# First cross-attention: the last unit normalised behind its transposes, a GpSimd order exchanged, a weight split and three groups of score tiles moved

## The chip, the cores and the metric

One Trainium2 chip, all 8 cores, each running the same program on its own copy of the inputs; core c writes the output tokens 8a + c. The metric is the device time of the slowest core in microseconds (us), lower is better. The eight cores' spans lie close together, from 1363.8 to 1375.6 us in the profiled execution. A time counts as faster or slower here from 2% on.

## What is computed

A two-layer pre-norm decoder on x of 2048 tokens by 256 channels, with a context of 1601 tokens:

```
x = x + mamba(layernorm(x))                      # selective scan, 512 channels, 16 states
x = x + cross_attention_0(layernorm(x), ctx)     # 8 heads of 32; q from x, k and v from ctx, no output projection
x = x + fp8_linear(layernorm(x))                 # x and a 256x256 weight rounded to fp8 by their largest magnitude
x = x + self_attention(layernorm(x))             # causal, 16 heads of 64, relative position bias
x = x + cross_attention_1(layernorm(x), ctx)     # with an output projection
x = x + block_quantised_mlp(layernorm(x))        # hidden 1024, gelu
```

The change lies in cross_attention_0, and at the start of what follows the fp8 layer. An attention's output for a query is the sum over keys of exp(score - top) times value, divided by the sum of the exponentials (the denominator).

## The kernel before

The stages run one after another, each in a block that all engines leave together: mamba, `cross_attention_0`, `feed_forward_fp8`, `own_tokens` (layer norm and split into two fp16 parts of all tokens and of the core's own 256), `self_attention` (whose projection starts it), `cross_attention_1`, `feed_forward_block`. Up to the fp8 layer every core works on all 2048 tokens.

**`attend`** serves both cross-attentions. The work is cut into units of 512 queries by 4 heads: NU = 8 units in the first one (2 units of 256 queries in the second). A unit runs over NK = 13 tiles of 128 keys. In one step (v, k), TensorE's queue holds, in this order: the first two heads' scores for key tile k of unit b = v-1; items of place "first"; `weigh` (probabilities times V, two key tiles behind, into one PSUM bank that all 13 tiles of a unit accumulate in), if that tile is not the unit's first; items "values"; the other two heads' scores; `weigh`, if it was the unit's first tile; items "scores"; `add_up` (the denominators, by a matmul against ones, which leaves the same number on the 32 partitions of a head); items "end". ScalarE turns each score tile into exponentials (L1473). The scores are filled into PSUM places that have to be exponentiated before they are used again. For key tiles 1, 2, 5 and 7 GpSimd adds the probabilities up instead (`prob_sum`, L1591).

**Rough groups.** For unit v, while unit v-1 is being scored, TensorE also fills rough scores (one fp16 product) of 128 queries by a quarter of the keys, and VectorE takes their maximum (L1529, 128x2 from 128x800 or 802). A group is two such fills; there are 16 groups to a unit, and `FOURS_AT` says in which step and place each stands: place number 4k+0 is "first" of step k, +1 "values", +2 "scores", +3 "end". The fills use two pairs of PSUM banks in turn, so a fill waits until VectorE has reduced the fill before last. The first unit's rough scores have an arrangement of their own.

**End of a unit.** ScalarE copies the value sums (`keep_o`, L1443) and the denominators (`keep_den`, L1450) out of PSUM, VectorE takes the reciprocals in four parts of 128x128 (L1562) in steps 4 to 7 of v = unit + 2, GpSimd multiplies (`normalise`, L1572), TensorE transposes the result back to tokens by channels in four 128x128 pieces (item "turn", L1335), and VectorE adds it to X (L1540). For the last unit (v = NU+1 = 9) nothing else is left to do meanwhile.

**Spare work.** During the last unit the stage also prepares the fp8 layer, on VectorE in two lots: first the largest magnitude of the fp8 weight (L1711) and the moments of 12 of the 16 token tiles; then, after the reciprocals' steps of v = 8, scale and rounding of the weight (L1737 to L1750), the normalisation of the 12 tiles (L99) and their largest magnitude (L134), and behind these unit 6's turn item (L1540). GpSimd has the two steps between the lots, in `spare_pool`: the power -1/2 of the 12 variances (L126, `early_norm.on_pool`), which the normalisation waits for, and a reduction over the partitions (L1715, `fp8_weights.on_pool`), which the scale waits for. Both stand behind `normalise` of unit 6.

**`own_tokens`** is a `layernorm` with hooks. VectorE's order: variances of tiles 0 to 7 and 8 to 15, the hook "vector" before (here `weights.lo`, L2312, the low fp16 part of the first projection weights), normalise tiles 0 to 7 (L99), `keep_own` (copies the picked own tokens, L2342), their variance, normalise tiles 8 to 15 and the own ones, then ten subtractions (L211) that follow TensorE's transposes (L241) and ScalarE's copies (L253). `weights.lo` waits for `weights.hi` on ScalarE (L2308), which waits for the weights' DMA, issued at the stage's start. GpSimd computes the powers (L220).

Of the kernel before, what the change touches and what calls it, by code (L numbers as in the profile page):

```python
# [12 lines left out]
ALU = mybir.AluOpType  # L13
# [4 lines left out]
P = 128  # L18
# [958 lines left out]
HEADS, HD = 8, 32  # L977
# [162 lines left out]
def attend(nc, g, name, x, QS, KS, q_hi, k_hi, V, k_laid, queries, q_written, proj_t=None, proj_b=None,  # L1140
# [10 lines left out]
    with ExitStack() as ctx:  # L1151
# [28 lines left out]
        for b in range(NU):  # L1180
# [4 lines left out]
                summed_by[b, sum_blocks[b][0], h] = summed_by[b, sum_blocks[b][1], h]  # L1185
            summed_all.append(counted.value)
        ones = sb("ones", [P, HD])

        place = g.xnT[:, :, :].rearrange("p k t -> p (k t)")
        prob_sum = place[:, 0:HPC * GROUP].rearrange("p (h q) -> p h q", q=GROUP)  # L1190
# [20 lines left out]

        slots = {(v, k): {"first": [], "values": [], "scores": [], "end": []} for v in range(NU + 2) for k in range(NK)}
        PLACES = ("first", "values", "scores", "end")
        FOURS_AT, ROWS_AT = (-2, 0, 3, 6, 8, 10, 13, 15, 18, 22, 25, 30, 33, 36, 39, 42), 47

        def add_items(v, place, items):
            at = divmod(v * NK * len(PLACES) + place, len(PLACES))
# [93 lines left out]
        def _(pe):  # L1311
            def fill(v, item, n):
                out = pair_banks(n)

                if user_before[n] is not None:
                    pe.wait_ge(*release[user_before[n]])
                if item[0] == "chunk":
                    _, unit, pair, qt, c = item
                    q, half = units[unit]
                    c0, width = chunk_of(item)  # L1320
                    t = q * QT + qt
                    for h in range(2):
                        r = (2 * pair + h) * HD
                        mm = pe.matmul(out[:, h, 0:width], q_hi[r:r + HD, half, t * P:(t + 1) * P], k_hi[r:r + HD, half, c0:c0 + width],  # L1324
                                       start=True, stop=True)
                elif item[0] == "rows":
                    pe.wait_ge(top_ready, 2 * v + item[2] + 1)
                    for h in range(2):
                        for qt in range(QT):
                            mm = pe.matmul(out[ROWS:P, h, qt * P:(qt + 1) * P], top_parts[:, item[2], qt, h, :], g.identb[:, :],  # L1330
                                           start=True, stop=True)
                elif item[0] == "turn":
                    pe.wait_ge(o_ready, v - 1)
                    for qt in range(QT):
                        mm = pe.transpose(out[:, 0, qt * P:(qt + 1) * P], o_norm[:, v % 2, qt * P:(qt + 1) * P], g.ident[:, :])  # L1335
                else:
                    pe.wait_ge(o_ready, NU)
                    pe.wait_ge(*proj_loaded)
                    for qt in range(QT):
                        for half in range(HALVES):  # L1340
                            mm = pe.matmul(out[:, 0, qt * C:(qt + 1) * C], o_norm[:, half, qt * P:(qt + 1) * P],
                                           proj_t[:, half, :], start=(half == 0), stop=(half == HALVES - 1))
                mm.then_inc(filled, 1)
# [139 lines left out]
        def _(dve):  # L1483
# [19 lines left out]
            def take(v, item, n):  # L1503
                out = pair_banks(n)
                if is_copied(item):
                    return
                dve.wait_ge(filled, n + 1)
                if item[0] == "chunk":
                    _, unit, pair, qt, c = item
                    width = chunk_of(item)[1]  # L1510
                    if unit == 0:

                        group = pair * QT + qt
                        first, second, third = (copy_place(group * (CHUNKS - 1) + i) for i in range(CHUNKS - 1))
                        FOLDS = 3
                        dve.wait_ge(copied, copies_upto[n])
                        dve.tensor_tensor(second, second, third, ALU.max).then_inc(folded, 1)
                        dve.tensor_tensor(first, out[:, :, 0:width], first, ALU.max).then_inc(freed, 1)

                        dve.wait_ge(folded, FOLDS * group + 1)  # L1520
                        dve.wait_ge(*release[n])
                        dve.tensor_tensor(first, first, second, ALU.max).then_inc(folded, 1)
                        dve.wait_ge(folded, FOLDS * group + 2)
                        dve.tensor_tensor(second[:, :, 0:width // 2], first[:, :, 0:width // 2], first[:, :, width // 2:width],
                                          ALU.max).then_inc(folded, 1)
                        dve.wait_ge(folded, FOLDS * group + 3)
                        dve.tensor_reduce(tops[:, pair, qt, :, c], second[:, :, 0:width // 2], AX_X, ALU.max).then_inc(taken, 1)
                    else:
                        dve.tensor_reduce(tops[:, pair, qt, :, c], out[:, :, 0:width], AX_X, ALU.max).then_inc(freed, 1)  # L1529
                    if (qt, c) == (QT - 1, CHUNKS - 1):  # L1530
                        top(v, pair, n)
                elif item[0] == "rows":
                    q, half = units[v]
                    head = half * HPC + 2 * item[2]
                    dve.tensor_copy(QS[ROWS:P, head:head + 2, q * GROUP:(q + 1) * GROUP], out[ROWS:P, :, 0:GROUP]  # L1535
                                    ).then_inc(freed, 1)
                elif item[0] == "turn":
                    q, half = units[v - 2]
                    xt = x[:, q * QT:(q + 1) * QT, half * P:(half + 1) * P]
                    dve.tensor_tensor(xt, out[:, 0, 0:GROUP].rearrange("p (t c) -> p t c", c=P), xt, ALU.add).then_inc(freed, 1)  # L1540
                else:
                    dve.wait_ge(x_biased, 1)
                    dve.tensor_tensor(x[:, :, :], out[:, 0, 0:QT * C].rearrange("p (t c) -> p t c", c=C), x[:, :, :],
                                      ALU.add).then_inc(freed, 1)

            for v, k in phases:

                if proj_t is not None and (v, k) == (NU - 1, 4):
                    split_bias(dve)
                if v == NU:  # L1550

                    if k == 0 and proj_t is None:
                        dve.wait_ge(*release[out_at[NU - 3]])
                    for part in {0: spare[:1], END["rden"][-1] + 1: spare[1:]}.get(k, ()):
                        part(dve)
                if k in END["rden"] and v >= 2:

                    part, width = k - END["rden"][0], GROUP // len(END["rden"])
                    dve.wait_ge(den_kept, v - 1)
                    if part == 0 and v >= 3:  # L1560
                        dve.wait_ge(o_ready, v - 2)
                    dve.reciprocal(rden[:, part * width:(part + 1) * width], den[:, part * width:(part + 1) * width]  # L1562
                                   ).then_inc(rden_ready, 1)
                for n, item in enumerate(ring[v, k], begins[v, k]):
                    take(v, item, n)

        @block.gpsimd
        def _(pool):
# [25 lines left out]
            for b in range(NU):  # L1594
# [5 lines left out]
                    normalise(b - 1)  # L1600
                if spare_pool is not None and b == NU - 1:
                    spare_pool(pool)
            normalise(NU - 1)


def cross_attention_0(nc, g, w):

    with ExitStack() as ctx:
# [12 lines left out]
        g.fp8_weights = Fp8Weights(nc, g, w)  # L1621

        def spare_pool(pool):
            g.early_norm.on_pool(pool)
            g.fp8_weights.on_pool(pool)

        spare = [lambda dve, parts=parts: [part(dve) for part in parts]
                 for parts in zip(g.fp8_weights.on_vector(), g.early_norm.on_vector())]
# [696 lines left out]
def own_tokens(nc, g, w):  # L2325


    with ExitStack() as ctx:
        moments = g.early_norm.moments
        own_xn = ctx.enter_context(nc.sbuf_tensor("own_xn", [P, NO, C], F32))  # L2330
        raw = ctx.enter_context(nc.sbuf_tensor("own_raw", [P, 3, KC, P], F32))
        picked, x_kept = nc.alloc_semaphore("own_picked"), nc.alloc_semaphore("own_x_kept")
        weights = PairWeights(nc, "own", w, g.w_parts)

        def pick_on_tensor(pe):
            pick_own(g, pe, range(UNIT_TILES, NT)).then_inc(picked, 1)

        def keep_own(dve):
            for o in range(NO):
                if o == NO - 1:  # L2340
                    dve.wait_ge(picked, 1)
                dve.tensor_copy(g.x_own[:, o, :], g.own_bank[o][:, 0:C]).then_inc(x_kept, 1)  # L2342
            dve.wait_ge(x_kept, NO)

        layernorm(nc, g, "own_ln", g.X, g.xn, g.xnT_hi, lambda sp: weights.load(sp, 0, 0, raw[:, :, :, :]), None,
                  {"tensor": pick_on_tensor, "scalar": lambda act: weights.hi(act, 0, 0, raw[:, :, :, :]),
                   "vector": lambda dve: weights.lo(dve, 0, 0, raw[:, :, :, :])},
                  None, g.xnT_lo, moments=moments, known=EarlyNorm.TILES, own=(g.x_own, own_xn, keep_own, g.xnT_own_hi, g.xnT_own_lo))


# [523 lines left out]
```

## Time and profile before

| what | us |
|---|---|
| time before, median of 2 runs | 1391.87 (1382.53 and 1401.21) |
| the profiled execution, whole | 1377.39 |
| its slowest core's span | 1375.6 |
| spans of its eight cores | 1363.8 to 1375.6 |
| first exponential of the first cross-attention, slowest core | 597.4 after the span's start |
| from a unit's first exponential to the next unit's, units 1 to 6 | 44.1 |
| the stage's last instruction ends | 954.35 |

The table's positions are microseconds after the start of the slowest core's span. A busy engine is not necessarily the one that sets the time: what an engine waited for, and what came next on it, has to be read around the edit.

### The profile page before, as it was taken

How to read it: one execution, taken by the hardware profiler on the slowest of the kernel's cores; microseconds unless marked ns; L12 is line 12 of the kernel's file. 1: busy time of each engine (PE TensorE's matmuls, PEld its weight loads, DVE VectorE, ACT ScalarE, POOL GpSimd, SP SyncE). 2: the span in 40 equal slices, each digit the busy share in tenths (PEclk: the TensorE clock that was granted, in tenths of full speed). 3: DMA queues.
4: the chain of work that ended last, by engine and by line, in shares of the span. 5: the costliest groups of instructions: out<-in, count | busy, mean ns of one | idle time of the engine just before them, and what ended most of it. 6: DMA issues, size and time to landing. Idle time of an engine off the chain costs nothing. (4 is left out here: it accounts for less than half of the span.)

```text
span 1375.6 us, 22870 instructions; the slowest of 8 cores (1363.8 to 1375.6 us)
## 1 busy us (share of the span) xinstructions
PE 1137.4 (83%) x8842; PEld 512.4 (37%) x8842; DVE 1077.9 (78%) x1431; ACT 835.3 (61%) x1445; POOL 636.7 (46%) x409
## 2 busy tenths in 40 slices
PE   5799789789868589569999999995479999997495
PEld 2323132223213125213323333231357777775162
DVE  5889999999998975677888888856866676665784
ACT  4577667758756624546666666682247766664373
POOL 1889989999999952113442334431400000001102
PEclk9778778778768667669999999997689999999597
DMA  6343542544537224900000000000111020001600
GB/s 177 78 112 97 131 123 79 137 107 107 140 85 179 82 64 102 198 1 1 2 1 2 1 2 1 2 2 10 21 39 36 13 81 9 9 6 24 160 3 8
DMA packets 52006, 83.60 MB, mean 61 GB/s; under 512 B 10568, under 2 KB 31706, under 8 KB 51898
## 3 DMA queue, kind: packets, MB, share of 16 engines
q1 hardware_dynamic: 49802, 82.13, 24.0%
q8 instruction: 70, 1.15, 0.4%
q10 hardware_dynamic: 2096, 0.01, 0.1%
q14 instruction: 38, 0.31, 0.1%
HBM read 60.19 MB, written 6.20 MB: 48 GB/s over the span
## 5 line engine op out<-in xcount | busy, mean ns | idle before, releaser
L1473 ACT ACTIVATE xa_att_probs<-psum 128x512 f32<-128x512 f32 (+1 forms) x468 | 256.3, 597 | 139.9 <-PE psum L1370 137.7
L788 DVE TENSOR_TENSOR_SCAN ssm_h<-psum,ssm_state,ssm_dbx 128x512 f32<-128x512 f32 x256 | 307.5, 1265 | 24.1 <-ACT psum L669 9.0
L556 POOL TENSOR_TENSOR ssm_dbx<-ssm_u,ssm_rows 128x1024 f32<-128x1024 f32 x128 | 299.0, 2359 | 16.5 <-DVE ssm_h L788 11.9
L1529 DVE TENSOR_REDUCE xa_att_tops<-psum 128x2 f32<-128x802 f32 (+1 forms) x240 | 225.1, 984 | 48.0 <-PE psum L1324 47.8
L906 PE MATMUL psum<-ssm_h,ssm_sum_states 128*64 128x512 f32 x512 | 182.6, 803 | 70.9 <-DVE ssm_h L797 67.0
L669 ACT ACTIVATE psum<-ssm_delta,ssm_a_neg 128x512 f32<-128x512 f32 x256 | 171.8, 686 | 81.9 <-DVE ssm_h L788 81.1
L1370 PE MATMUL psum<-xa_qs,xa_ks 128*32 128x512 f16 (+1 forms) x2040 | 159.4, 370 | 9.7 <-DVE xa_qs L1535 4.3
L1591 POOL TENSOR_TENSOR xnT<-xa_att_probs 128x512 f32<-128x512 f32 x32 | 39.7, 1273 | 195.2 <-ACT xa_att_probs L1473 195.2
L564 POOL TENSOR_TENSOR ssm_h<-ssm_h,ssm_rows 128x1024 f32<-128x1024 f32 (+1 forms) x64 | 120.4, 1882 | 4.0 <-ACT ssm_state L682 4.0
L906 PEld LDWEIGHTS psum<-ssm_h,ssm_sum_states 128*64 128x64 f32 x512 | 40.4, 164 | 201.5 <-issue 90.8
L1382 PE MATMUL psum<-xa_att_probs,xa_v 128*32 128x512 f32 (+1 forms) x832 | 111.6, 598 | 0.0
L1370 PEld LDWEIGHTS psum<-xa_qs,xa_ks 128*32 128x32 f16 (+1 forms) x2040 | 52.5, 96 | 140.3 <-ACT xa_att_probs L1473 98.4
L2720 DVE TENSOR_REDUCE sa_neg_top<-psum 128x1 f32<-128x1024 f32 x48 | 58.8, 1225 | 51.1 <-PE psum L2601 51.1
L1392 PE MATMUL psum<-xa_att_probs,xa_att_ones 128*32 128x512 f32 (+2 forms) x792 | 95.3, 544 | 0.2 <-ACT xnT L1450 0.2
L1591 POOL TENSOR_TENSOR xnT<-xnT,xa_att_probs 128x512 f32<-128x512 f32 x60 | 75.0, 1282 | 43.0 <-ACT xa_att_probs L1473 43.0
L797 DVE TENSOR_TENSOR ssm_h<-ssm_h,psum 128x1024 f32<-128x1024 f32 (+1 forms) x64 | 91.6, 1432 | 0.9 <-ACT ssm_state L682 0.9
L868 PE MATMUL psum<-xnT,ssm_w_in 128*128 128x512 f32 x128 | 76.2, 740 | 10.3 <-DVE ssm_xi L765 9.4
L1324 PE MATMUL psum<-xa_k_hi,xa_q_hi 32*128 32x400 f16 (+2 forms) x512 | 63.1, 367 | 24.8 <-DVE xa_att_tops L1529 10.2
L874 PE MATMUL psum<-ssm_xi,ssm_w_x 128*128 128x512 f32 (+1 forms) x136 | 76.9, 718 | 3.1 <-ACT ssm_gate L624 3.1
L2566 POOL TENSOR_TENSOR sa_lift<-sa_common,sa_neg_top 128x4 f32<-128x4 f32 x8 | 1.6, 200 | 160.9 <-DVE sa_common L2735 160.9
L2458 DVE SCALAR_TENSOR_TENSOR sa_ks<-psum,sa_ks 64x512 f16<-64x512 f32 x64 | 44.0, 688 | 28.2 <-ACT sa_ks L2442 26.4
L677 ACT COPY psum<-ssm_rows 128x512 f32<-128x512 f32 x64 | 37.4, 584 | 42.8 <-DVE ssm_h L797 42.7
(288 smaller groups left out, 1830.1 us busy)
## 6 DMA issues: line engine op xcount, KB each, us to landing
ssm_rows<-ssm_bc_rows SPq DMA_DIRECT2D x128, 256.0 KB, 4.0
ssm_delta<-early SPq DMA_DIRECT2D x28, 256.0 KB, 4.1
ssm_u<-early SPq DMA_DIRECT2D x28, 256.0 KB, 5.6
xa_qs<-xa_q_scratch SPq DMA_DIRECT2D x12, 256.0 KB, 11.2
xa_ks<-xa_k_scratch SPq DMA_DIRECT2D x3, 800.5 KB
xa_ks<-context_keys_scratch SPq DMA_DIRECT2D x3, 800.5 KB, 10.8
X<-in_x SPq DMA_DIRECT2D x4, 512.0 KB, 9.5
early<-in_ctx_t SPq DMA_DIRECT2D x2, 800.5 KB, 6.4
```

Of the source, the lines that this page charges most:

```text
L556: pool.tensor_tensor(dbx[:, s % 2, i:i + 2, :], u[:, half, i:i + 2, :], rows[:, s % ROWS, 0:1, :].to_broadcast([P, 2, W]), ALU.mult).then_ ...
L564: pool.tensor_tensor(h[:, s % HS, ND - mine:ND, :], h[:, s % HS, ND - mine:ND, :], rows[:, s % ROWS, 1:2, :].to_broadcast([P, mine, W]), A ...
L669: act.activation(da_bank[at % DA][:, :], delta[:, half, i, :], ACT.Exp, scale=a_neg[:, half * ND + i, pair:pair + 1]).then_inc(da_ready, 1)
L788: dve.tensor_tensor_scan(h[:, s % HS, i, :], da_bank[(s * ND + i) % DA][:, :], dbx[:, s % 2, i, :], state[:, at:at + 1], ALU.mult, ALU.add ...
L797: dve.tensor_tensor(h[:, s % HS, 0:mine, :], h[:, s % HS, 0:mine, :], c_bank[:, :].rearrange("p (o t) -> p o t", o=1).to_broadcast([P, min ...
L906: mm = pe.matmul(y_bank[i // PACK][i % PACK * HALF:(i % PACK + 1) * HALF, :], sum_states[:, :], h[:, s % HS, i, :], start=(pair == 0), sto ...
L1370: mm = pe.matmul(place[r0:r1, j * GROUP:(j + 1) * GROUP], KS[:, head, k * P + r0:k * P + r1], QS[:, head, q * GROUP:(q + 1) * GROUP], star ...
L1382: mm = pe.matmul(o_bank[h * HD:(h + 1) * HD, 0:GROUP], V[0:rows, k, hd:hd + HD], probs[0:rows, slot, h, :], start=(k == 0), stop=(k == NK ...
L1392: mm = pe.matmul(den_bank[h * HD:(h + 1) * HD, 0:GROUP], ones[0:rows, :], probs[0:rows, slot, h, :], start=(k == 0), stop=(k == NK - 1 and ...
L1473: act.activation(probs[0:rows, at % PROBS, i * TOGETHER:(i + 1) * TOGETHER, :].rearrange("p h q -> p (h q)"), score_place(n)[0:rows, :], A ...
L1529: dve.tensor_reduce(tops[:, pair, qt, :, c], out[:, :, 0:width], AX_X, ALU.max).then_inc(freed, 1)
L1591: pool.tensor_tensor(prob_sum[:, h, :], before, probs[:, (b * NK + k) % PROBS, h, :], ALU.add).then_inc(summed, 1)
```

## The change

There are five edits.

1. In `attend`, for the first cross-attention's last unit only: no reciprocals in steps 4 to 7 and no `normalise`. TensorE transposes the denominators (4 pieces, into the second bank of the pair) and the unnormalised sums (4 pieces, first bank). VectorE takes the reciprocal of one column per head (128x16), multiplies the transposed sums by it into the place of `rden` (128x512, the 16 numbers spread over 32 columns each), and adds the product to X. The denominators and sums are as before copied out by ScalarE.
2. In `spare_pool` the two steps of GpSimd change places.
3. In `own_tokens`, `weights.lo` moves from ahead of the normalisation of tiles 0 to 7 to the start of `keep_own`, behind it.
4. Three entries of `FOURS_AT` change: group 4 from 8 to 9, group 6 from 13 to 12, group 10 from 25 to 26.
5. One tile of 128x16 and one semaphore are added.

```diff
-        FOURS_AT, ROWS_AT = (-2, 0, 3, 6, 8, 10, 13, 15, 18, 22, 25, 30, 33, 36, 39, 42), 47
+        FOURS_AT, ROWS_AT = (-2, 0, 3, 6, 9, 10, 12, 15, 18, 22, 26, 30, 33, 36, 39, 42), 47
...
                 elif item[0] == "turn":
-                    pe.wait_ge(o_ready, v - 1)
+                    if v == NU + 1:
+                        pe.wait_ge(den_kept, NU)
+                        pe.wait_ge(o_kept, NU)
+                        for qt in range(QT):
+                            pe.transpose(out[:, 1, qt * P:(qt + 1) * P], den[:, qt * P:(qt + 1) * P], g.ident[:, :])
+                    else:
+                        pe.wait_ge(o_ready, v - 1)
                     for qt in range(QT):
                         mm = pe.transpose(out[:, 0, qt * P:(qt + 1) * P], o_norm[:, v % 2, qt * P:(qt + 1) * P], g.ident[:, :])
...
-                    dve.tensor_tensor(xt, out[:, 0, 0:GROUP].rearrange("p (t c) -> p t c", c=P), xt, ALU.add).then_inc(freed, 1)
+                    turned = out[:, 0, 0:GROUP].rearrange("p (t c) -> p t c", c=P)
+                    if v == NU + 1:
+                        dve.reciprocal(rden_turned[:, :], out[:, 1, 0:GROUP].rearrange("p (n d) -> p n d", d=HD)[:, :, 0]
+                                       ).then_inc(share_step, 1)
+                        dve.wait_ge(share_step, 1)
+                        dve.wait_ge(o_ready, NU - 1)
+                        dve.tensor_tensor(rden.rearrange("p (n d) -> p n d", d=HD), out[:, 0, 0:GROUP].rearrange("p (n d) -> p n d", d=HD),
+                                          rden_turned[:, :].rearrange("p (n o) -> p n o", o=1).to_broadcast([P, QT * HPC, HD]),
+                                          ALU.mult).then_inc(share_step, 1)
+                        dve.wait_ge(share_step, 2)
+                        turned = rden.rearrange("p (t c) -> p t c", c=P)
+                    dve.tensor_tensor(xt, turned, xt, ALU.add).then_inc(freed, 1)
...
-                if k in END["rden"] and v >= 2:
+                if k in END["rden"] and v >= 2 and (v <= NU or proj_t is not None):
...
-            normalise(NU - 1)
+            if proj_t is not None:
+                normalise(NU - 1)
...
         def spare_pool(pool):
+            g.fp8_weights.on_pool(pool)
             g.early_norm.on_pool(pool)
-            g.fp8_weights.on_pool(pool)
...
         def keep_own(dve):
+            weights.lo(dve, 0, 0, raw[:, :, :, :])
...
-                  {"tensor": pick_on_tensor, "scalar": lambda act: weights.hi(act, 0, 0, raw[:, :, :, :]),
-                   "vector": lambda dve: weights.lo(dve, 0, 0, raw[:, :, :, :])},
+                  {"tensor": pick_on_tensor, "scalar": lambda act: weights.hi(act, 0, 0, raw[:, :, :, :])},
```

## Rows read from the trace of the kernel before

**Rows 1.** The page: its span, and busy time with share and instructions.

```profile
span 1375.6 us, 22870 instructions; the slowest of 8 cores (1363.8 to 1375.6 us)
PE 1137.4 (83%) x8842; PEld 512.4 (37%) x8842; DVE 1077.9 (78%) x1431; ACT 835.3 (61%) x1445; POOL 636.7 (46%) x409
```

**Rows 2.** Windows: stretch, length, busy PE, PEld, DVE, ACT, POOL, granted clock, DMA.

```profile
774.50:818.70 44.20, 41.94 (x478) 13.28 (x472) 37.43 (x46) 29.08 (x55) 16.14 (x13) 1.00 0.01 2
```

**Rows 3.** Timeline, stage's end: start, busy, engine, line, operation, count, [idle before, releaser].

```profile
927.69 2.29 POOL L126 TENSOR_TENSOR early_rstd<-early_vareps,mhalf 128x12 f32<-128x12 f32 x1
...
935.60 0.38 POOL L1715 PARTITION_ALL_REDUCE early<-early  x1 [5.63 <-issue]
...
936.01 0.15 DVE L1737 TENSOR_SCALAR early<-early 128x1 f32<-128x1 f32 x1 [18.85 <-POOL early L1715]
...
939.68 3.97 DVE L99 TENSOR_SCALAR xn<-X,early_meanvar,early_rstd 128x256 f32<-128x256 f32 x12
...
943.36 0.59 ACT L1450 COPY xnT<-psum 128x512 f32<-128x512 f32 x1 [1.13 <-PE psum L1399]
943.68 3.35 DVE L134 TENSOR_REDUCE early_amax<-xn 128x1 f32<-128x3072 f32 x1
...
947.66 3.38 DVE L1562 RECIPROCAL xnT<-xnT 128x128 f32<-128x128 f32 x4
951.13 1.26 POOL L1572 TENSOR_TENSOR xnT<-xnT 128x512 f32<-128x512 f32 x1 [15.15 <-DVE xnT L1562]
...
953.66 0.69 DVE L1540 TENSOR_TENSOR X<-psum,X 128x512 f32<-128x512 f32 x1 [2.62 <-PE psum L1335]
```

**Rows 4.** Timeline: a turn in mid-stage at full clock, and a one-column reciprocal.

```profile
900.80 0.65 PE L1335 MATMUL psum<-ident,xnT 128*128 128x128 f32 x4
...
901.49 0.69 DVE L1540 TENSOR_TENSOR X<-psum,X 128x512 f32<-128x512 f32 x1 [0.17 <-PE psum L1335]
...
936.20 0.16 DVE L1738 RECIPROCAL early<-early 128x1 f32<-128x1 f32 x1
```

**Rows 5.** Timeline, next stage: GpSimd's power alone and beside VectorE's normalisation.

```profile
956.71 0.74 POOL L220 TENSOR_TENSOR early_rstd<-early_vareps,mhalf 128x2 f32<-128x2 f32 x1 [4.33 <-DVE early_vareps L185]
...
957.62 0.73 DVE L99 TENSOR_SCALAR xn<-X,early_meanvar,early_rstd 128x256 f32<-128x256 f32 x2
957.79 0.79 POOL L220 TENSOR_TENSOR early_rstd<-early_vareps,mhalf 128x2 f32<-128x2 f32 x1 [0.33 <-DVE early_vareps L185]
```

**Rows 6.** Timeline of `own_tokens`, around the moved split.

```profile
995.20 3.43 POOL L220 TENSOR_TENSOR early_rstd<-early_vareps,mhalf 128x8 f32<-128x8 f32 x2 [1.54 <-DVE early_vareps L185]
...
1000.71 0.96 DVE L2312 SCALAR_TENSOR_TENSOR w_parts<-own_raw,w_parts 128x768 f16<-128x768 f32 x1 [3.80 <-ACT w_parts L2308]
1001.59 2.67 DVE L99 TENSOR_SCALAR xn<-X,early_meanvar,early_rstd 128x256 f32<-128x256 f32 x8
...
1004.17 0.75 DVE L2342 COPY x_own<-psum 128x256 f32<-128x256 f32 x2
```

**Rows 7.** Timeline, steps 2 to 4 of a unit in mid-stage, groups 5 to 7.

```profile
784.94 1.89 DVE L1529 TENSOR_REDUCE xa_att_tops<-psum 128x2 f32<-128x800 f32 x2 [0.33 <-PE psum L1324]
...
787.62 3.69 DVE L1529 TENSOR_REDUCE xa_att_tops<-psum 128x2 f32<-128x800 f32 x4 [0.79 <-PE psum L1324]
...
788.67 0.34 PE L1324 MATMUL psum<-xa_k_hi,xa_q_hi 32*128 32x400 f16 x2 [0.54 <-DVE xa_att_tops L1529]
...
789.57 0.34 PE L1324 MATMUL psum<-xa_k_hi,xa_q_hi 32*128 32x400 f16 x2 [0.56 <-DVE xa_att_tops L1529]
...
790.29 1.09 ACT L1473 ACTIVATE xa_att_probs<-psum 128x512 f32<-128x512 f32 x2 [1.24 <-PE psum L1370]
```

**Rows 8.** Windows, columns as in rows 2: the granted clock from stage to stage.

```profile
947.00:988.00 41.00, 13.54 (x62) 8.69 (x63) 33.43 (x70) 8.26 (x12) 12.96 (x20) 0.50 0.10 18
...
1001.60:1015.20 13.60, 8.18 (x36) 7.41 (x36) 12.92 (x35) 5.33 (x10) 0.92 (x1) 0.50 0.01 1
1015.20:1060.00 44.80, 43.30 (x478) 31.69 (x479) 29.89 (x47) 33.16 (x58) 0.00 (x0) 1.00 0.19 54
```

More of the change, by code:

```diff
@@ L1187, in attend @@
         ones = sb("ones", [P, HD])
+        rden_turned, share_step = sb("rden_turned", [P, QT * HPC]), sem("share_step")
         place = g.xnT[:, :, :].rearrange("p k t -> p (k t)")
```

## The prediction

> **What bounds the kernel now.** I read the page first [rows 1]. TensorE is busy 83% and VectorE 78% of the span: no engine bounds the whole, and each edit has to be read where it stands. The stages are closed by a common end, so time won inside one moves everything behind it by as much.
>
> The windows view of one unit of scores [rows 2] shows TensorE busy 41.94 of 44.20 us. The middle of the first cross-attention is therefore TensorE's, with about 2.3 us to spare per unit, half of it at one place: the two fills of group 7, before which TensorE stood 0.54 and 0.56 us until VectorE had reduced the fills before them [rows 7].
>
> The timeline of the stage's end [rows 3] shows another bound. ScalarE has the last denominators at 943.36 + 0.59 = 943.95. The stage ends at 953.66 + 0.69 = 954.35. In between TensorE is idle and VectorE is the bound: it waited 18.85 us for GpSimd's reduction, until 936.01, then ran without a pause through weight rounding, normalisation and largest magnitude, and only at 947.66 came to the last reciprocals. Behind these follow GpSimd's multiplication, the turn, the addition.
>
> The timeline of the own-token stage [rows 6] shows VectorE idle for 3.80 us before the low part of the weights, with eight normalisations queued behind it whose inputs were there.
>
> **Edit 1, last unit turned.** Removed from the path: four reciprocals, 3.38 us; GpSimd's multiplication, 951.13 + 1.26 = 952.39; the turn from there to 953.66, 1.27 us [rows 3]. In mid-stage, at full clock, a turn takes 901.49 - 900.80 = 0.69 us [rows 4]. Added: four more transposes, at most another 0.65 us. They need only ScalarE's copies, so they run beside VectorE's spare work: 943.95 + 0.1 for the hop + 0.69 + 0.65 = 945.4. The clock is still the full one then, since its fall came at 947.0 [rows 8], after TensorE had stood from about 943.4. At half clock each turn would take twice that, and the last transpose would end near 946.5.
>
> On VectorE a 128x16 reciprocal is added. One column took 0.16 us [rows 4], 128 columns 3.38 / 4 = 0.85, so 16 take about 0.25. The multiplication from PSUM, 128x512, has no row of its own; the nearest is the addition of the same size from PSUM, 0.69 [rows 4]. Its upper end is 0.98, what half of the 1.89 us for two 800-wide reductions gives [rows 7], should the spread operand be slower. I take 0.69, the same size. The addition stays at 0.69. With two hops of 0.03 that is 1.7 us.
>
> **Edit 2, GpSimd's order.** The reduction's result reached VectorE at 936.01, and the power before it had ended at 929.98: 6.03 us, of which 5.63 were an idle start [rows 3]. Put first, it begins at 927.69 and delivers at 933.7, so VectorE's chain starts 2.3 us earlier. The power then ends at 936.0. The normalisation needs it at 939.68 - 2.3 = 937.4: 1.4 us of cover. If the cover is gone, each microsecond late is one on the chain. VectorE's chain is free for the last unit at 947.66 - 2.3 = 945.4, beside TensorE's 945.4. Without edit 2, edit 1 would wait for VectorE until 947.7.
>
> Edits 1 and 2 together: the stage ends at 945.4 + 1.7 = 947.1 in place of 954.35, **7.2 us** less; 6.1 with the transposes at half clock, 0.3 less with the slower multiplication.
>
> GpSimd's power would now run beside VectorE's rounding of the weight. In the next stage a power took 0.74 us alone and 0.79 beside a normalisation [rows 5], so 2.29 would become 2.4 and stay covered. The Trainium skill, GPSIMD Engine Reference, section Specifications, says that GpSimd shares its SBUF interfaces with VectorE and contends with instructions in a two-port mode or with two SBUF inputs. If the power stood until the rounding was done, it would end 2.3 us too late, which is a rival below.
>
> **Edit 3, the weights' low part.** The first of the two powers is ready near 995.20 + 3.43 / 2 = 996.9 [rows 6]. The eight normalisations, 2.67 us, then run from 997.0 to 999.6 inside the 3.80 us of waiting. The split runs as before from 1000.71 to 1001.67, because it waits for ScalarE and a DMA, which stay. The own-token copies follow at 1001.67 and not at 1004.17: **2.5 us**. Queued behind the wait now are copies, own moments and the second eight normalisations, as far behind it as they can be. TensorE's first four transposed banks come earlier too. The last ten subtractions follow with the same spacing. Range: 0 if something I don't see holds the stage, 3.0 if TensorE's second half runs faster.
>
> **Edit 4, the groups.** Group 4, from 8 to 9: in step 2 the `weigh` is that of a unit's first key tile, which stands behind the second scores, so "first" and "values" are adjacent there. Nothing changes: 0. Group 6, from 13 to 12, is filled before the `weigh` of step 3 and not behind it. VectorE, idle 0.79 us before it [rows 7], gets it at about 786.9, when it has finished group 5 (784.94 + 1.89). TensorE pays with a wait of about 0.5 us for the bank of the second fill, but then the two waits at group 7 shrink to about 0.3 in sum. Worked through, the next scores can start 0.7 us earlier; ScalarE, which still has two exponentials of step 3 to do, lets 0.5 of it through to the exponentials that began at 790.29. Behind that TensorE is the bound, so 0.5 us stays. Group 10, from 25 to 26, only changes the order in a stretch where TensorE has no gap: 0. There are seven units with such groups (units 1 to 7 are roughed out beside 0 to 6): 7 x 0.5 = **3.5 us**. Bounds: both waits vanish, 7 x 1.1 = 7.7 gained; or the new wait of 0.5 comes on top, 3.5 lost. The second cross-attention has one such unit of half size; I count 0, within 0.5 either way.
>
> **Sum.** 7.2 + 2.5 + 3.5 = 13.2 us. On the profiled execution: 1377.4 - 13.2 = 1364.2. That execution lies 14.5 us under the median of the two runs and 5 under the lower one. The three together average 1387.0, and I set the forecast on that: 1387.0 - 13.2 = 1374, which is 0.95% less; against the median itself it would be 1378.7.
>
> **Rivals.** (a) *The groups give nothing*, or lose up to 3.5: the new wait before group 6's second fill takes what group 7's gave. For it: group 6 lies in TensorE's way before scores and `weigh`. Against it: VectorE's 0.79 us of idleness. The gain is 9.7 to 6.2, on 1387.0 that is 1377 to 1381.
>
> (b) *The power comes late*: shared access, or a second idle start of 5.6 us for an ordinary instruction behind the reduction. The latter ends it at 933.7 + 5.6 + 2.3 = 941.6, 4.2 after its due time, so edits 1 and 2 give 3.0; the former gives 4.9. Against it: rows 5 and, for the idle start, that the multiplication at 951.13 came at once (though it had had time). Time 1376 to 1378.
>
> (c) *The clock stays at half past the own-token stage*, the rival for slower. The granted clock fell at 947.0 and was back at 988.0, and fell again at 1001.6 and was back at 1015.2, just before the projection, where TensorE is busy 43.30 of 44.80 us at full clock [rows 8]. The fall at 1001.6 came with TensorE's pause before the first transposes. Edit 3 rearranges these pauses. If the second stretch became like the first, 41 us long, and fell in TensorE's pause between the two batches of transposes, near 994 in the new order of things, it would last until 1035. The projection, which began soon after 1015.2, would begin near 1003 and have 32 us of it, and lose half of these, 16 us. It decides from 26 us of overlap on, where the 13.2 are gone. Time 1387 + 3 = 1390, just slower than before. For it: such stretches exist. Against: TensorE works before the projection as it did.
>
> (d) *More than worked out*: both waits at group 7 go, 7.7 in place of 3.5: 1370.
>
> (e) *The change doesn't do what it says* in edit 3: the stage is held by the weights' DMA anyway. The gain is 10.7, 1376.
>
> **Chances.** Forecast 0.48, (a) 0.23, (b) 0.10, (c) 0.07, (d) 0.07, (e) 0.05. All but (c) lie within 12 us; what widens the range is the base, whose three executions lie between 1377.4 and 1401.2. Low: 1377.4 - 18 = 1359, with (d). High: (c) and an upper base left out in part, 1392. A 2% change is 28 us, and about what a measurement of this kernel can tell from no change: no case gives that by itself, and only with a low or high base: faster 0.05, same 0.92, slower 0.03.
>
> **What would show each step.** Edit 1: one reciprocal of 128x16 about 1.7 us before the stage's end, no multiplication on GpSimd behind the reduction and the power, eight transposes in a row. Edit 2: the scale's first instruction about 6 us behind GpSimd's multiplication of unit 6 and the normalisation without a wait. Edit 3: eight normalisations before the split, the wait before it down from 3.80 to about 1.1 us. Edit 4: units of 43.6 us, not 44.1 (from a unit's first exponential to the next unit's), and one wait of about 0.5 before group 6's second fill. The forecast is wrong if units stay at 44.1, if VectorE waits for the power, or if the projection begins at half clock.

## The result, and the profile after

| | before | changed |
|---|---|---|
| median, us (runs) | 1379.77 (42) | 1390.36 (44) |
| ratio | | 0.995, 95% interval 0.9932 to 0.9969 |
| ratio again, beside the experiments | | 0.9953, interval 0.9941 to 0.9965 |

Both medians hold executions in which a part of the cores ran at a lower clock, more of them in the second column, and the profiled execution did so on cores 0, 1, 6 and 7; the ratios leave such executions out, and I read the profile on core 3, whose span is 1367.3 us. The change makes the kernel 0.5% faster, about 6.5 us where I forecast 13.2. That is clear of 1 by the interval, and far below the 2% from which this document calls a time faster.

I measure each run by three pieces, as medians over its eight cores. The **stretch** runs from the first exponential of the first cross-attention to the end of the stage's last instruction; on core 3 before it is 954.35 - 597.4. The **fp8 layer** runs from there to the own-token stage's first DMA, the **own-token stage** from that DMA to the next stage's first DMA.

| us | stretch | one unit | fp8 layer | own-token stage | sum of three |
|---|---|---|---|---|---|
| before | 356.9 | 44.14 | 40.7 | 20.5 | 418.1 |
| changed | 353.5 | 43.79 | 40.8 | 18.3 | 412.7 |
| predicted | 346.2 | 43.64 | 40.7 | 18.0 | 404.9 |

A second profile of the change gives 411.6, which is 6.5 us less than before. In mid-stage a unit agrees between the cores within 0.02 us. The fp8 layer differs more (38.7 to 41.4 us on single cores of the same kernel), and so does the first unit of the stretch (43.2 to 45.4 before), so a difference under 1 us in these two pieces says little by itself. The last unit, from its first exponential to the stage's end, is free of the first unit's scatter: 48.3 us before, 46.8 after (medians).

One row of the first exponentials (instructions of one line of the changed kernel; L1480 is the old L1473), then the timeline of the stage's end, core 3, columns as in rows 3:

```profile
L1480 ACT ACTIVATE xa_att_probs<-psum x468: 583/597/691, 596.4 to 1333.3; 128x512 f32<-128x512 f32 x144, 65x512 f32<-65x512 f32 x12
```

```profile
930.01 0.38 POOL L1734 PARTITION_ALL_REDUCE early<-early  x1 [5.63 <-issue]
930.42 0.15 DVE L1756 TENSOR_SCALAR early<-early 128x1 f32<-128x1 f32 x1 [16.62 <-POOL early L1734]
...
933.37 0.69 DVE L1769 TENSOR_TENSOR early<-early 128x512 bf16<-128x512 f32 x1
937.52 2.31 POOL L126 TENSOR_TENSOR early_rstd<-early_vareps,mhalf 128x12 f32<-128x12 f32 x1 [7.13 <-issue]
...
939.94 3.96 DVE L99 TENSOR_SCALAR xn<-X,early_meanvar,early_rstd 128x256 f32<-128x256 f32 x12 [5.88 <-POOL early_rstd L126]
940.01 0.59 ACT L1457 COPY xnT<-psum 128x512 f32<-128x512 f32 x1 [1.13 <-PE psum L1406]
940.69 0.63 PE L1338 MATMUL psum<-ident,xnT 128*128 128x128 f32 x4 [0.76 <-issue]
941.16 0.60 PE L1342 MATMUL psum<-ident,xnT 128*128 128x128 f32 x4
943.94 3.35 DVE L134 TENSOR_REDUCE early_amax<-xn 128x1 f32<-128x3072 f32 x1
947.31 0.69 DVE L1558 TENSOR_TENSOR X<-psum,X 128x512 f32<-128x512 f32 x1
947.92 0.25 DVE L1549 RECIPROCAL xa_att_rden_turned<-psum 128x16 f32<-128x16 f32 x1
948.20 0.69 DVE L1553 TENSOR_TENSOR xnT<-psum,xa_att_rden_turned 128x512 f32<-128x512 f32 x1
948.92 0.69 DVE L1558 TENSOR_TENSOR X<-xnT,X 128x512 f32<-128x512 f32 x1
```

The last unit itself is as forecast: 0.25 + 0.69 + 0.69 us on VectorE, and the eight transposes are done at 941.76, long before VectorE asks for them. But VectorE, free at 934.06, waits 5.88 us for the power. GpSimd finished the reduction at 930.39 and stood idle for 7.13 us before the power. In rows 3 the instruction behind the reduction came 15.15 us later and was waiting for VectorE anyway, so the length of this time could not be seen.

Its start could be. The trace has two records named MODIFY_POOL_CONFIG in GpSimd's instruction queue (POOLq), and they stand under the line of the next ordinary instruction, right at the end of the reduction. The first row is the kernel before, where that instruction is the last unit's multiplication, the second the changed kernel, where it is the power (count, ns, first and last start):

```profile
L1572 POOLq MODIFY_POOL_CONFIG  x2: 82/82/83, 935.9 to 936.0; - x2
L126 POOLq MODIFY_POOL_CONFIG  x2: 83/83/83, 930.3 to 930.4; - x2
```

From the second pair to the power it is 7.1 us. Before, the multiplication was held for another reason, and the same time ran out under its wait.

The unit in mid-stage and the own-token stage, core 3 (the first row is a window as in rows 2, the others timeline rows):

```profile
774.50:818.30 43.80, 42.25 (x476) 13.51 (x472) 37.54 (x46) 29.08 (x55) 16.17 (x13) 1.00 0.01 2
```

```profile
782.62 3.71 DVE L1536 TENSOR_REDUCE xa_att_tops<-psum 128x2 f32<-128x800 f32 x4 [0.33 <-PE psum L1325]
...
990.61 0.40 SPq L2322 DMA_DIRECT2D own_raw<-in_l_wk_t  x1
...
992.60 2.67 DVE L99 TENSOR_SCALAR xn<-X,early_meanvar,early_rstd 128x256 f32<-128x256 f32 x8
994.35 0.85 ACT L2327 ACTIVATE w_parts<-own_raw 128x768 f16<-128x768 f32 x1 [8.58 <-DMA own_raw<-in_l_wv_t]
995.23 0.96 DVE L2331 SCALAR_TENSOR_TENSOR w_parts<-own_raw,w_parts 128x768 f16<-128x768 f32 x1
996.10 0.75 DVE L2362 COPY x_own<-psum 128x256 f32<-128x256 f32 x2
```

Groups 5 and 6 are now reduced in one run, without the 0.79 us of idleness of rows 7. The eight normalisations fill the time before the split, which doesn't wait at all on this core (0 to 1.2 us over the eight cores, 2.6 to 3.8 before).

### The profile page after: what moved, and what is told of

It is laid out like the page before. It is cut to its first block and busy times, and to the rows that moved or that the text cites. A ratio compares the mean times of both kernels' runs of the same rounds, so it can differ in the third digit from the quotient of the medians.

```text
span 1392.9 us, 22874 instructions; the slowest of 8 cores (1362.1 to 1392.9 us)
## 1 busy us (share of the span) xinstructions
PE 1167.4 (84%) x8846; PEld 532.5 (38%) x8846; DVE 1077.6 (77%) x1429; ACT 835.2 (60%) x1445; POOL 636.6 (46%) x408
## 5 line engine op out<-in xcount | busy, mean ns | idle before, releaser
L1480 ACT ACTIVATE xa_att_probs<-psum 128x512 f32<-128x512 f32 (+1 forms) x468 | 256.2, 597 | 137.6 <-PE psum L1377 135.2
L906 PEld LDWEIGHTS psum<-ssm_h,ssm_sum_states 128*64 128x64 f32 x512 | 41.8, 171 | 202.0 <-issue 90.9
L1325 PE MATMUL psum<-xa_k_hi,xa_q_hi 32*128 32x400 f16 (+2 forms) x512 | 64.8, 370 | 18.1 <-DVE xa_att_probs L1525 8.8
L2477 DVE SCALAR_TENSOR_TENSOR sa_ks<-psum,sa_ks 64x512 f16<-64x512 f32 x64 | 44.1, 689 | 43.2 <-ACT sa_ks L2461 41.5
```

The lines of the kernel that those rows point to most:

```text
L906: mm = pe.matmul(y_bank[i // PACK][i % PACK * HALF:(i % PACK + 1) * HALF, :], sum_states[:, :], h[:, s % HS, i, :], start=(pair == 0), sto ...
L1480: act.activation(probs[0:rows, at % PROBS, i * TOGETHER:(i + 1) * TOGETHER, :].rearrange("p h q -> p (h q)"), score_place(n)[0:rows, :], A ...
```

## The experiments

The theory after the result: behind the reduction over the partitions GpSimd needs about 7 us before its next ordinary instruction. I call it the reload; the two records show where it starts, and what GpSimd does until the next instruction is not in the trace. The rivals were contention with VectorE, and a need of the power instruction alone. Where no ratio is given, a run is read by the pieces of one profiled execution.

**GpSimd's old order in the changed kernel.**

```diff
         def spare_pool(pool):
-            g.fp8_weights.on_pool(pool)
             g.early_norm.on_pool(pool)
+            g.fp8_weights.on_pool(pool)
```

> The changed kernel with GpSimd's two steps in their old order (power first, then the reduction). I read every run by one stretch: from the stage's first exponential to the end of its last instruction, 356.9 us before (954.35 - 597.4) and 353.2 after the change (949.61 - 596.4). Reload theory: behind the reduction GpSimd needs about 7 us before its next ordinary instruction (7.13 us idle in the changed kernel), and in the new order the power stands there. With the old order the normalisation doesn't wait; VectorE is free for the last unit 947.7 - 597.4 - 2.4 = 347.9 after the first exponential, and the last unit costs 1.7 more: stretch 349.6, 3.6 shorter than the change. Rival, shared access: the power is slow beside VectorE's rounding, whatever stands before it; then it runs in 2.29 us here because VectorE is idle, and the stretch is the same 349.6, so this run alone doesn't part the two, but the idle time of GpSimd behind the reduction does (none is seen here). Rival, the old order was no better: stretch 353.2 or more.

Stretch 349.7 us, as expected. But the sum stayed: 412.6 against the change's 412.7, ratio 0.9951 (0.9918 to 0.9984). The fp8 layer had grown from 40.8 to 44.7. The next stage's first power, core 3:

```profile
936.63 0.69 DVE L1558 TENSOR_TENSOR X<-xnT,X 128x512 f32<-128x512 f32 x1
...
940.51 0.17 DVE L185 TENSOR_SCALAR early_vareps<-early_meanvar 128x2 f32<-128x2 f32 x1
945.36 1.54 POOL L220 TENSOR_TENSOR early_rstd<-early_vareps,mhalf 128x2 f32<-128x2 f32 x2 [21.41 <-issue]
946.12 1.54 DVE L99 TENSOR_SCALAR xn<-X,early_meanvar,early_rstd 128x256 f32<-128x256 f32 x4 [5.45 <-POOL early_rstd L220]
```

GpSimd had been free for 21.41 us and still wasn't ready: the reload had moved behind the stage's end. The two records moved with it. They now stand under the line of the new stage's power, at 938.5, just behind the stage's first DMA at 938.39 and 6.9 us before the power:

```profile
L220 POOLq MODIFY_POOL_CONFIG  x2: 11/11/11, 938.5 to 938.5; - x2
```

So the reload starts when the next ordinary instruction comes up in GpSimd's queue, not when the reduction ends. VectorE did nothing from 940.68 to 946.12, and the idle time was as long as ever.

**The exchange alone in the kernel before** (edit 2, nothing else).

> The kernel before with edit 2 alone. Reload theory: the reduction ends 2.3 us earlier, then 7.1 us idle and the power 2.3, so the normalisation begins 3.4 us later than before (it waits about 5.9 us for the power) and the stretch grows from 356.9 to about 360.4. What I predicted of edit 2: 354.6, 2.3 shorter.

```profile
924.60 0.38 POOL L1715 PARTITION_ALL_REDUCE early<-early  x1 [5.70 <-issue]
931.61 2.31 POOL L126 TENSOR_TENSOR early_rstd<-early_vareps,mhalf 128x12 f32<-128x12 f32 x1 [6.63 <-issue]
```

Stretch 360.8, last unit 51.9 us: edit 2 by itself costs 3.9 us of the stretch, and the sum of the three grows from 418.1 to 422.1. My forecast for it has the wrong sign.

**A small addition behind the reduction in the changed kernel.**

```diff
+        self.spare_sum = g.early[:, at[6] + 8:at[6] + 9]
...
         pool.partition_all_reduce(self.amax_all, self.amax, P, RMAX).then_inc(self.reduced, 1)
+        pool.tensor_tensor(self.spare_sum, self.amax, self.amax, ALU.add)
```

> The changed kernel with one more GpSimd instruction, an addition of 128x1, between the reduction and the power; its result isn't used. Reload theory: any ordinary instruction behind the reduction meets the idle time, so the 7 us stand before the small addition and the power follows it at once; the stretch is 353.2 + 0.1 to 0.3. Rival, the power alone needs something loaded: the addition starts at once behind the reduction and the 7 us stand before the power. Rival, shared access with VectorE: the idle time is split or moves with VectorE's rounding.

```profile
937.69 0.18 POOL L1736 TENSOR_TENSOR early<-early 128x1 f32<-128x1 f32 x1 [7.07 <-issue]
937.85 2.31 POOL L126 TENSOR_TENSOR early_rstd<-early_vareps,mhalf 128x12 f32<-128x12 f32 x1
```

The 7.07 us stand before the addition, whose work is one column, and the power follows at once in 2.31 us. So the power alone is not what needs the time. Contention with VectorE falls as well, as the cause of the idle time: in the change VectorE's rounding had ended at 934.06, 3.5 us before the power started, and in the old-order run the idle time stood beside an idle VectorE. The stretch is 353.4.

**Edit 1 alone in the kernel before.**

> The kernel before with edit 1 alone. Theory: the last unit turned shortens the stretch by 4.9 (356.9 to 352.0: without the exchange VectorE is free for it at 947.7), but takes away the instruction that started GpSimd's reload under cover, so the reload falls into the fp8 layer and lengthens it by about 4 us, to 44 to 46. Sum 396 to 398 against 397.6 before: edit 1 alone gives nothing to 1.5 us. What I predicted for it alone: 4.9 us, with the fp8 layer unchanged.

Stretch 351.8, fp8 layer 45.0, own-token stage 20.9: sum 417.7 against 418.1. By itself, edit 1 wins 5.1 us and gives 4.3 of them back in the next stage, because the multiplication it removes was what had the reload done under cover. GpSimd's idle time behind the reduction is 21.33 us here on core 3, as with the old order.

**The old order and the small addition together**, in the changed kernel.

> The changed kernel with GpSimd's old order and one small addition (128x1, result unused) behind the reduction. The old order alone gave a stretch of 349.7 us, but from its end to the own-token stage's first DMA 44 to 46 us passed instead of 40.8: GpSimd's first power of the fp8 stage started at 945.36 after 21.41 us of idleness, though it was due at 939.6. Theory: the reload starts only when the next ordinary instruction comes up in GpSimd's queue; before the change that was the last unit's multiplication, which waited anyway and hid it, and edit 1 took this instruction away. Then the small addition starts it under cover: its idle time is about 7 us and ends near 10 us before the stage's end, the stretch stays 349.7 and the fp8 layer's goes back to 40.8, so the two together are 390.5 in place of 394.1 for the change and 397.6 before. Rival: the longer fp8 layer of the old order comes from something else (clock, the DMAs at its start); then it stays at 44 to 46 us.

```profile
919.30 0.38 POOL L1735 PARTITION_ALL_REDUCE early<-early  x1 [5.67 <-issue]
...
926.39 0.19 POOL L1736 TENSOR_TENSOR early<-early 128x1 f32<-128x1 f32 x1 [6.71 <-issue]
...
935.44 0.74 POOL L220 TENSOR_TENSOR early_rstd<-early_vareps,mhalf 128x2 f32<-128x2 f32 x1 [8.86 <-DVE early_vareps L185]
```

Stretch 349.8, fp8 layer 40.8, sum 408.8: the 4 us come back, with one instruction that computes nothing. Ratio 0.9939 (0.992 to 0.9959).

**The groups one at a time**, each in the kernel before.

Group 6, then group 10:

```diff
-        FOURS_AT, ROWS_AT = (-2, 0, 3, 6, 8, 10, 13, 15, 18, 22, 25, 30, 33, 36, 39, 42), 47
+        FOURS_AT, ROWS_AT = (-2, 0, 3, 6, 8, 10, 12, 15, 18, 22, 25, 30, 33, 36, 39, 42), 47
```

```diff
-        FOURS_AT, ROWS_AT = (-2, 0, 3, 6, 8, 10, 13, 15, 18, 22, 25, 30, 33, 36, 39, 42), 47
+        FOURS_AT, ROWS_AT = (-2, 0, 3, 6, 8, 10, 13, 15, 18, 22, 26, 30, 33, 36, 39, 42), 47
```

> The kernel before with group 6 alone moved (13 to 12). If my account of edit 4 holds, this is all of its gain: units of 43.79 us instead of 44.14, as in the changed kernel. If group 10 carries it, 44.14 stays.

> The kernel before with group 10 alone moved (25 to 26). I predicted 0: units of 44.14 us. Rival: group 10 gives or costs up to 0.3, so that group 6's is not the 0.35 seen; its step 6 took 2.99 us before and 3.07 after the change, step 7 2.47 and 2.39.

Units of 43.71 us with group 6 alone and 44.23 with group 10 alone, against 44.14 before. Group 6 gives 0.43 per unit, group 10 costs 0.09, and together they are the change's 43.79 within 0.01, which leaves nothing for group 4; it had no run of its own and changes no engine's order of instructions.

**The split back in its old place** in the changed kernel (edit 3 undone).

> The changed kernel with the own weights' low part back ahead of the first eight normalisations. If edit 3 gave 2.5 us by itself, the own-token stage (from its first DMA to the next stage's) takes 20.5 to 21 us again instead of 18.0 to 19.1. If part of its gain came from the clock, which was at half from 1001.6 to 1015.2 before and from 1001.2 to 1011.4 after, less comes back.

The own-token stage takes 20.7 us. The change timed again had 18.1, the first profile 18.3: edit 3 gives 2.4 to 2.6 us.

**Reduction and power earlier.** In the changed kernel the weight's largest magnitude is found one unit earlier, and GpSimd's two steps stand ahead of its additions for the last unit.

```diff
+                if early_find is not None and (v, k) == (NU - 1, 8):
+                    early_find(dve)
...
             for b in range(NU):
+                if spare_pool is not None and b == NU - 1:
+                    spare_pool(pool)
                 for k in sum_blocks[b][1:]:
                     add(b, k)
...
-                if spare_pool is not None and b == NU - 1:
-                    spare_pool(pool)
...
```

> The changed kernel with the weight's largest magnitude found by VectorE one unit earlier (step 8 of v = 7), and GpSimd's two steps ahead of its additions for the last unit, where it stood idle for 20 us, instead of behind unit 6's multiplication. Reload theory: reduction and reload (6 + 7 us) lie in that idle stretch; weight rounding, normalisation and largest magnitude then run behind unit 6's reciprocals while TensorE scores, and the stage's end waits only for the last denominators, eight transposes and three VectorE instructions: the stretch is 347.1, 6.1 shorter than the change and 9.8 shorter than before. If the power comes too late for GpSimd's additions of tile 2 (they were due 17.4 us after unit 7's first additions could begin), ScalarE waits for them and up to 4 us come back: 351. If VectorE's end work were not what held the stage, the stretch would stay at 353.

Stretch 347.2 us, a tenth from the forecast, last unit 40.8, and the fp8 layer stays at 40.8. Its five timed executions spread from 1370.9 to 1461.3 us, too far for a ratio, so I timed the next version instead.

**The same with group 10 back in its place**, and **the change again** beside it.

> The version that the runs so far point to: edits 1 and 3, group 6 alone moved, the weight's largest magnitude one unit earlier, and GpSimd's reduction and power ahead of its additions for the last unit. The early version's stretch was 347.2 us with units of 43.80; with group 10 back in its place the units are 43.71, so the stretch is 347.2 - 7 x 0.08 = 346.6; the fp8 layer 40.8 and the own-token stage 18.0 to 19.1 as in the change. Together 356.9 + 40.7 + 20.8 = 418.4 before, 353.2 + 40.9 + 18.4 = 412.5 for the change, 405.9 here: 12.5 less than before, ratio 0.991 against the kernel before, and 0.995 to 0.996 against the change.

> The changed kernel itself, unaltered, timed beside the version above on the same chip. Stretch 353.2, fp8 layer 40.9, own-token stage 18.4 as in its first profile; ratio 0.995 against the kernel before (6 of 1375 us).

Ratios 0.991 (0.9895 to 0.9924) and 0.9953 (0.9941 to 0.9965) against the kernel before; the new version's times lie below both others, by 12 and 6 us (median 1362.11, beside 1367.88 and 1373.9 on the same chip). Its units are 43.70 and its stretch 347.3, not 346.6. Cores 4 and 6 have 346.3 and 346.4. Cores 0 to 3 met 4 to 6 us of granted clock at 0.81 in the last unit, which took 41.5 to 41.8 us there and 40.8 on the other four; on cores 5 and 7 it was the first unit, 45.1 us where the others took 44.2 to 44.4. The end of its stage, core 3:

```profile
895.05 2.32 POOL L126 TENSOR_TENSOR early_rstd<-early_vareps,mhalf 128x12 f32<-128x12 f32 x1 [9.67 <-DVE early_vareps L121]
...
903.49 1.40 DVE L1769 TENSOR_SCALAR early<-early 128x512 int32<-128x512 int32 x1
906.07 5.59 POOL L1611 TENSOR_TENSOR xnT<-xnT,xa_att_probs 128x512 f32<-128x512 f32 x4 [1.47 <-ACT xa_att_probs L1480]
907.95 7.75 DVE L99 TENSOR_SCALAR xn<-X,early_meanvar,early_rstd 128x256 f32<-128x256 f32 x12
915.73 3.35 DVE L134 TENSOR_REDUCE early_amax<-xn 128x1 f32<-128x3072 f32 x1
...
930.73 0.26 DVE L1549 RECIPROCAL xa_att_rden_turned<-psum 128x16 f32<-128x16 f32 x1 [9.00 <-PE psum L1342]
```

VectorE now waits 9.00 us for the last unit's transposes: the end belongs to TensorE and ScalarE again.

## Why the prediction was right and wrong

The sign, "within 2%" and the range held; the size was twice what came. Of the three signs by which I would know the forecast to be wrong, two appeared: VectorE waits 5.88 us for the power, and the projection begins at half clock (which turned out harmless, below). By its own steps:

- **Edit 1, its own instructions: right.** The transposes took 1.16 us behind the copy (941.76 - 940.60) where I had 1.4, the three VectorE instructions 1.7, and the multiplication of unknown price 0.69. Not seen was that the removed GpSimd multiplication did a second job.
- **Edit 2: the step that failed.** "The power then ends at 936.0", with 1.4 us of cover. It put the power right behind the reduction as if only the way into it had a price (5.63 of idle start), and none the way out. The way out costs 6.6 to 7.4 us on core 3 of these runs. In the trace before this was covered by a wait of 15.15 us put down to VectorE [rows 3], which gave no lower bound. But the two queue records under the multiplication's line, at 935.9, were there to be seen, and the same two records stand in front of the reduction, whose idle start I had priced. Alone, the exchange costs 3.9 us instead of giving 2.3. In the full change it brings nothing either way, since with edit 1 the reload has to fall somewhere: before the power, 412.7, or in the next stage, 412.6. Edits 1 and 2 gave 1.4 us on core 3, not 7.2: from the last unit's first exponential to the stage's end it took 48.3 us before and 46.9 after.
- **Rival (b)** was this, with a chance of 0.10 and 5.6 for the idle time. With the measured 7.1 its 3.0 us become 1.5, which is what came. Its other half, a power slowed by shared access, was not put to the test: the power came only after the rounding was over.
- **Edit 3: right**, 2.5 predicted, 2.4 to 2.6 measured. I expected 1.1 us of waiting to remain; on core 3 the weights came 1.2 us sooner behind their first DMA and none did.
- **Edit 4: right in direction, too large, and its waits came out otherwise.** The term of 0.5 us per unit for group 6 measured 0.43; "Group 10 ... 0" measured 0.09 lost. In sum 7 x 0.35 = 2.4 us, not 3.5. I had a new wait of 0.5 us before group 6's second fill, and 0.3 left of the two at group 7. TensorE, core 3, groups 6 and 7 of the same unit:

```profile
784.56 0.34 PE L1325 MATMUL psum<-xa_k_hi,xa_q_hi 32*128 32x400 f16 x2 [0.18 <-DVE xa_att_tops L1536]
...
786.26 0.46 PE L1325 MATMUL psum<-xa_k_hi,xa_q_hi 32*128 32x400 f16 x4
```

The new wait is 0.18 us and both at group 7 are gone, 0.92 us less in sum, yet the unit is only 0.34 shorter. A wait taken from TensorE here is not worth its length. Where the rest went is open; 0.31 of it shows as more busy time (42.25 against 41.94 in the unit's window).
- **Rivals (a) and (e)** fall with these numbers. Of (d) the condition came true, both waits at group 7 vanished, and the gain did not: 2.4 us, not 7.7. For (c), half clock in the projection, core 3 shows little: its projection starts at 990.61 + 17.95 = 1008.6, and the stretch at half clock ends at 1011.4 (windows, columns as in rows 2):

```profile
1001.20:1011.40 10.20, 7.28 (x27) 5.15 (x28) 6.00 (x11) 3.01 (x7) 0.00 (x0) 0.50 0.14 39
1011.40:1060.00 48.60, 48.60 (x523) 34.93 (x522) 32.25 (x48) 38.09 (x66) 0.00 (x0) 1.00 0.15 42
```

That is 2.8 us at half clock, at most 1.4 lost, far from the 26 at which (c) would decide. Over the eight cores the projection met 0 to 5.9 us at half clock in the change, and 0 to 5.9 before as well, where core 3 was the one core without any: the change did not bring it.

- **The base** was off as well: 1387.0 as the mean of three executions, 1379.8 as the median of 42. That the forecast of 1374 comes so close to 1379.8 x 0.995 = 1373 is luck: a base 7 us too high and a gain nearly 7 us too large cancel. The changed kernel's median of all executions, 1390.4, lies only 1.6 us inside the range, and not for the reason, (c), that I had given for its upper end.

## What to carry to other kernels

An instruction that goes away may have been the one behind which an engine did something unseen; ask of each removed instruction what started with it, look under its line for records of the engine's queue and not only of the engine, and ask of each wait that ends late whether the engine itself was ready. When a moved operation changes what an engine has loaded, price the way back too, and put both under a wait, if need be with a tiny instruction that starts it. An exchange of two steps on a third engine is worth one run by itself: here edit 2 alone would have shown its sign at once.

## What the runs showed of the hardware

GpSimd's reduction over the partitions had an idle start of 5.4 to 5.7 us on core 3 of these runs. The Trainium skill, GPSIMD Engine Reference, section Instruction dispatch, puts about 6 us on the first call of a newly loaded function, with which this agrees. New to me was the same again afterwards, 6.6 to 7.4 us before the next ordinary instruction, be it a power or an addition of one column, and that it doesn't start until such an instruction comes up: with none before the stage's end GpSimd stood idle for over 21 us and then needed the 7 all the same. The two MODIFY_POOL_CONFIG records mark its start.

VectorE and GpSimd slow each other in the version with the earlier reduction: twelve normalisations took 7.75 us, 3.97 without GpSimd's additions [rows 3]. Four of them ran beside the additions, at 1.27 to 1.38 us each (first row below), and the eight behind them at 0.40. The rounding's integer step took 1.40 us (0.43 in the change, second row), and four additions 5.59 instead of the 5.02 of the old-order run. All of it is covered there by VectorE's wait of 9.00 us.

```profile
L99 DVE TENSOR_SCALAR xn<-X,early_meanvar,early_rstd x4: 1265/1378/1383, 907.9 to 911.7; 128x256 f32<-128x256 f32 x4
931.72 0.43 DVE L1766 TENSOR_SCALAR early<-early 128x512 int32<-128x512 int32 x1
```
